# Per-block copy of the first expert weights: from VectorE to a DMA within SBUF issued by SyncE, two buffers to eight

## The diff under test

The copy of the first weights is taken from VectorE's program. SyncE issues it as a DMA from `w1_sb` to `block_w1`, behind the load of the same block's rows. Each block's buffer now comes from a ring of eight, with a semaphore of its own. SyncE reads the experts' numbers into registers, four at a time, and so waits for `experts_known` before its first block.

```diff
-        block_w1 = [sb(f"block_w1_{n}", [P, H + HC])[:, :] for n in range(2)]
+        block_w1 = [sb(f"block_w1_{n}", [P, H + HC])[:, :] for n in range(RING)]
...
-        b_w1 = sem("b_w1")
+        b_w1 = [sem(f"b_w1_{n}") for n in range(RING)]
...
+            sp.wait_ge(experts_in, 16 * (2 + 2 * HC))
+            sp.wait_ge(experts_known, 16)
+
-            def load_block(a, n, _):
+            def load_block(a, n, experts):
                 free = number(a, n) + 1 - RING
                 wait(sp, b_done, free)
                 wait(sp, b_token, free)
                 rows = table_blocks[bass.ds(number(a, n), 1), :, :].rearrange("n p c -> p (n c)")
                 sp.dma_start(block_in[a % RING], rows).then_inc(b_in[a % RING], 16)
-
-            blocks(sp, load_block)
+                wait(sp, b_relu, free)
+                sp.dma_start(block_w1[a % RING], w1_sb[:, bass.ds(experts[3], 1), :].rearrange("p a h -> p (a h)"))\
+                  .then_inc(b_w1[a % RING], 16)
+
+            blocks(sp, load_block, mybir.EngineType.SP)
...
-            def weights_of(a, n, expert):
-
-                wait(dve, b_relu, number(a, n) - 1)
-                dve.tensor_copy(block_w1[a % 2], w1_sb[:, bass.ds(expert, 1), :].rearrange("p a h -> p (a h)"))\
-                   .then_inc(b_w1, 1)
-
...
             def block_step(a, n, experts):
-                weights_of(a, n, experts[3])
                 if a > 2:
                     output_of(a - 3, n, experts[0])
...
-                                          ACT.Relu, bias=block_w1[a % 2][:, H + c:H + c + 1])
+                                          ACT.Relu, bias=block_w1[a % RING][:, H + c:H + c + 1])
...
-                pe.wait_ge(b_w1, t + 1)
+                pe.wait_ge(b_w1[a % RING], 16 * (uses(a, n) + 1))
                 wait(pe, b_relu, t - 1)
                 for c in range(HC):
-                    last = pe.matmul(ps_up(a)[:, c * P:(c + 1) * P], block_w1[a % 2][:, c * P:(c + 1) * P],
+                    last = pe.matmul(ps_up(a)[:, c * P:(c + 1) * P], block_w1[a % RING][:, c * P:(c + 1) * P],
                                      block_T[a % 2], start=True, stop=True)
```

## The computation

```python
x = x + attention(layernorm(x), Wq, Wk, Wv)                # 4 x 1024 x 128
n = layernorm(x)
scores = softmax(n @ w_router + b_router)                  # 8 experts
idx, prob = argmax(scores), max(scores)
h = relu(n @ w1[idx] + b1[idx])                            # 128 -> 256
x = x + prob * (h @ w2[idx] + b2[idx])                     # 256 -> 128
```

## Where the time went without the edit

| | before |
|---|---|
| median of three runs | 257.84 us |
| the profiled execution: its time, its span | 257.6 us, 255.9 us |
| PE, DVE, ACT, POOL busy | 212.3, 145.7, 131.5, 107.1 us |
| copies of the first weights on DVE (L669) | 39, 13.0 us busy, 335 ns each |
| scatters of the block outputs on POOL (L440) | 39, 38.0 us busy, 975 ns each |
| loads of blocks (SyncE's queue) | 39, 130.0 KB each, 2.3 us to landing |
| DMA busy, slices 31 to 38 of 40, in tenths | 2 5 4 6 6 5 6 4 |

### Its profile

How to read it: one execution, slowest core, us unless ns; L and a number is a source line. 1 busy time by engine, 2 the same in 40 slices (tenths; PEclk the granted TensorE clock), 3 DMA queues, 4 the chain that set the end, 5 groups by cost and what they waited for, 6 DMA issues and landing times.

```text
span 255.9 us, 4389 instructions
## 1 busy us (share of the span) xinstructions
PE 212.3 (83%) x1110; PEld 159.7 (62%) x1110; DVE 145.7 (57%) x573; ACT 131.5 (51%) x372; POOL 107.1 (42%) x188
## 2 busy tenths in 40 slices
PE   5746999999999999999999999913187999898800
PEld 5614765767667676666667675512186999897700
DVE  3548253565957948947839645180601787676700
ACT  2533365576576574765564663513003787767600
POOL 4850200501363362350530713607260577777770
PEclk9995799999999999999999999995569999999985
DMA  4999920000010020020010110201125466564100
GB/s 123 308 368 386 318 84 1 1 0 3 0 51 34 3 73 12 0 83 4 14 69 3 42 42 3 81 6 42 42 83 158 123 178 167 151 181 142 56 4 0
DMA packets 17661, 21.97 MB, mean 86 GB/s; under 512 B 4465, under 2 KB 13940, under 8 KB 17636
## 3 DMA queue, kind: packets, MB, share of 16 engines
q1 hardware_dynamic: 13572, 10.13, 15.0%
q0 software_dynamic: 4064, 11.56, 12.2%
HBM read 10.12 MB, written 12.01 MB: 86 GB/s over the span
## 4 chain that ended last, share of the span: by engine, by line
PE 65%; DVE 11%; DMA 6%; issue 5%; POOL 4%; ACT 4%; SPq 1%; POOLq 1%; DVEq 0%; ACTq 0%
PE ps_u L941 20%; PE ps_t L930 16%; PE ps_s L910 5%; PE ps_s L1041 5%; PE ps_t L1050 5%; DMA out<-block_out,block_token 3%; PE ps_m L964 3%; PE ps_s L949 2%; PE ps_m L867 2%; PE ps_m L958 2%; DMA x_all<-in_L_attn_x 1%; DVE stats L457 1%; POOL rstd L341 1%; POOL out L440 1%; DMA expert_rows<-pay,position 1%
## 5 line engine op out<-in xcount | busy, mean ns | idle before, releaser
L930 PE MATMUL ps_t<-qT,keysT 128*128 128x512 f32 x192 | 74.8, 505 | 0.3 <-DVE keysT L483 0.3
L941 PE MATMUL ps_u<-probsT,xn 128*128 128x512 f32 x128 | 65.7, 596 | 0.0
L738 ACT ACTIVATE probsT<-ps_t 128x512 f32<-128x512 f32 x64 | 38.3, 598 | 47.0 <-PE ps_t L930 46.1
L930 PEld LDWEIGHTS ps_t<-qT,keysT 128*128 128x128 f32 x192 | 36.4, 193 | 28.0 <-issue 18.9
L440 POOL DMA_INDIRECT out<-block_out,block_token x39 | 38.0, 975 | 21.0 <-ACT block_token L831 11.9
L339 POOL TENSOR_SCALAR rstd<-mv 128x4 f32<-128x4 f32 x16 | 4.1, 256 | 97.3 <-DVE mv L461 97.2
L516 DVE TENSOR_REDUCE neg_max<-ps_s 128x1 f32<-128x1024 f32 x32 | 38.2, 1213 | 7.6 <-PE ps_s L910 7.6
L415 POOL DMA_INDIRECT expert_rows<-pay,position x32 | 32.2, 1008 | 17.8 <-issue 13.1
L839 ACT ACTIVATE hiddenT<-ps_s,block_w 128x128 f32<-128x128 f32 x78 | 24.5, 366 | 5.3 <-PE ps_s L1041 3.6
L1041 PE MATMUL ps_s<-block_T,block_w 128*128 128x128 f32 x156 | 24.7, 281 | 1.9 <-ACT block_T L826 1.9
L941 PEld LDWEIGHTS ps_u<-probsT,xn 128*128 128x128 f32 x128 | 23.0, 189 | 4.7 <-issue 1.0
(11 more groups left out here) (120 smaller groups left out, 295.3 us busy)
## 6 DMA issues: line engine op xcount, KB each, us to landing
block_in<-expert_rows SPq DMA_DIRECT2D x39, 130.0 KB, 2.3
expert_rows<-pad_rows POOLq DMA_DIRECT2D x1, 2600.0 KB, 21.0
expert_rows<-pad_rows POOLq DMA_DIRECT2D x1, 2470.0 KB, 14.0
w_sb<-in_L_ffn_w SPq DMA_DIRECT2D x1, 1024.0 KB, 10.1
w_sb<-in_L_ffn_w SPq DMA_DIRECT2D x2, 512.0 KB, 18.3
out<-block_out,block_token POOLq DMA_INDIRECT x39
x_all<-in_L_attn_x SPq DMA_DIRECT2D x2, 256.0 KB, 3.0
b_rep<-in_L_ffn_b SPq DMA_DIRECT2D x1, 512.0 KB, 7.3
```

What stands on the lines that cost most here:

```text
L738: act.activation(probsT[:, n % RING_P, :], ps_t[c % 2][:, :], ACT.Exp).then_inc(exp_ready, 1)
L930: last = pe.matmul(ps_t[c % 2][:, :], keysT[:, kh, at:at + P], qT[:, p % 3, qh, :], start=(n == 0), stop=(n == 2))
L941: pe.matmul(ps_u[:, :], xn[:, (p // PER_BATCH) * KC + c, :], probsT[:, n % RING_P, :], start=(c == 0), stop=(c == KC - 1)).then_inc(mixed, 1)
```

## On the chip

Slower: a run takes 3.0% more time than it did.

| | before | after |
|---|---|---|
| median of the runs | 257.88 us (257.36 to 258.07) | 265.59 us (264.94 to 266.36) |
| ratio, 95% interval | | 1.0303 (1.0276 to 1.033) |
| profiled execution: time, span | 257.6, 255.9 us | 265.43, 263.7 us |
| first and last scatter on GpSimd start at | 199.98, 248.62 us | 203.75, 256.44 us |
| last load of a block issued at | 235.3 us | 248.19 us |

The change costs 7.7 us (265.59 - 257.88), as much as the last scatter moved: 256.44 - 248.62 = 7.8 us. Of this, 3.8 us (203.75 - 199.98) were lost before the first scatter, and 4.0 us between the first and the last: 52.7 us (256.44 - 203.75) against 48.6.

What follows compares the result with a forecast made beforehand. The prediction took GpSimd's scatters, 1.28 us apart, to bound the kernel from its first block output on. It added 3.0 us for a later first scatter and 0.3 us for a bubble to 257.84: 261.1 us, range 259.6 to 265.5.

Steps and rivals of the forecast that it cites:

- the term for the late start: Before the first scatter: SyncE waits for the list, loads go out 2.0 us later, first scatter 3.0 us later, near 203.0.
- the term for what follows the first scatter: Between first and last scatter: the same 48.6 us as before, with 0.3 us added for a bubble.
- GpSimd binds from its first scatter on, as before: Experts' part: 39 scatters stay 1.28 us apart, 48.6 us in all, if SyncE's work per block stays under 1.28 us.
- The 0.47 us: SyncE's block loads: time of one DMA issue, taken as 3.32 / 7; two issues a block make 0.95 us.
- a bubble behind the start: GpSimd's stretch after the late first scatter: an allowance of 0.3 us added to the sum.
- only VectorE waited for the list before: Start of the blocks before the change: SyncE issued block 0's rows at 193.13; VectorE's first copy started at 195.17.
- The DMA queues take the extra 132 KB a block: Experts' part: the DMA queues, half busy in this stretch, carry the added copies; a condition for keeping the 48.6 us.
- What leaves VectorE is off the path: Experts' part: the 39 copies, 13.0 us of VectorE's busy time, are off the path; they gate at most block 0.

## Review

### Why the prediction was wrong

The forecast was 261.1 us, range 259.6 to 265.5; measured were 265.59 us. The kernel got slower, as forecast, but the forecast was too small by 4.5 us. Of these, 0.6 us are missing from the term for the late start, and most of the rest from the term for what follows the first scatter: 0.3 us were put there and 4.0 lost.

**The main cause.** SyncE, which loads the blocks, no longer runs ahead of the rest of the experts' part. Each block costs it two DMA issues, and every fourth block a read of the experts' numbers: 5.18 us for four blocks, 1.30 us each, and with its long issues 1.40 us on average, while GpSimd, the pacer before, needs 1.28. That it is the issues, and what they cost, was shown from two sides. With the copies cut to an eighth of their bytes the kernel took 265.82 us, as slow as with whole ones; with the copies of every second block back on VectorE it took 262.00 us, and the time from GpSimd's first to its last scatter fell from 52.69 to 48.69 us, the 48.64 of before. So some 4.0 of the 7.7 us are SyncE's stream and 3.6 the late start.

**The step that failed: GpSimd binds from its first scatter on, as before.** The prediction took over the 48.6 us from the kernel before on the condition that SyncE's two issues a block, 0.95 us and register work, stay under 1.28 us. This step failed. The 0.47 us came from seven like loads in a row. Alternating with a copy, a load took 0.53 us and a copy 0.49, with about 0.1 us of semaphore and address work ahead of each: 1.26 us, and 1.30 with the reads. The prediction named more than 1.28 us as a danger, and put only 0.3 us on a bubble behind the start.

**A pacer without slack loses every stall.** At 5.18 us for four blocks, 38 steps would have been 49.2 us; SyncE took 53.0. Of the rest, 3.8 us, three issues of 1.20, 1.62 and 1.49 us instead of about 0.5 make 2.8. What GpSimd met first was something else at the same three places: rows whose load had been issued ahead of the long issue landed 3.8, 3.6 and 4.4 us later, where the median is 2.7. Its gaps behind them make 2.2 of the 4.0 us. The last of them ended at 244.89, and from there GpSimd went on at 1.28 us to its last scatter, at 256.44. Without that last late landing the end would have moved by some 0.4 us only, as an estimate from the rows says: a later load, issued at 245.87 and transposed at 248.11, would have held a later scatter at about 250.95 (2.84 us on, as from 242.05 to 244.89), and it stood at 251.34. In the kernel before, one load took 0.90 us to issue and one landing 3.4 us, and neither cost anything, since SyncE waited 25.1 us at the ring. In the windows around the three long issues the profile has one packet of 16 KB each on an instruction queue (kind: packets, MB, share of 16 engines):

```profile
q8 instruction: 1, 0.02, 2.8%
```

That is the changed kernel's us 223 to 226, around the issue at 224.25. The packet, the long issue and the late landing stand together in time; which of them causes which was not tried. The Trainium skill, "Runtime: NRT & Kernel Launch", section "Instruction fetch mechanics", says that a sequencer fetches its instructions in blocks of 16 KiB by a DMA queue of its own, and that the cost of a block boundary is mostly hidden. The size agrees with the trace; if the fetch is what makes these issues long, about 1 us each is not hidden here.

**The late start: right in kind, 0.6 us too small.** The prediction had SyncE's first load 2.0 us later, because it must wait for the list, and the first scatter 3.0 us later, because the rows of block 2 are the fifth issue. The trace has the first load 2.0 us later (195.15 against 193.13) and the first scatter 3.6 us later, counted from the last table writes. Missing was TensorE's clock: idle for 2.7 us before block 0, it was granted 0.50 in us 198 to 200, and four matmuls took 1.06 us, against 0.61 at 1.00. The two levels are 1.2 and 2.4 GHz. With 22 more idle transposes ahead of block 0 the clock stayed at 1.00 there and the first scatter came 1.05 us earlier, but the kernel took 266.22 us. Its clock fell a little later, to 0.84 in us 203.6 to 214, behind another wait for rows, and SyncE's stream of loads was as long as without them, 53.1 against 53.0 us; so this run shows what the clock does to the first scatter and not what it does to the total. With the wait and the register reads alone the kernel took 260.53 us, 2.4 us above before, and its first scatter came 1.9 us later. The prediction also has it that only VectorE waited for the list before; TensorE's program waits for it too, ahead of its first transpose (195.27), which changes nothing in the sum.

**The DMA queues take the extra 132 KB a block: right.** With the same traffic put on the kernel before, in half as many issues, the kernel took 258.97 us, 0.85 us above before, at a DMA share of 0.82, and GpSimd's scatters stood as close as before (48.85 against 48.64 us).

**What leaves VectorE is off the path: right, as far as the runs show.** VectorE's busy time fell by 9.4 us (145.7 to 136.3 us), and GpSimd's steps of 1.28 us did not become shorter in any of the runs.

The Trainium skill, "DMA: Bandwidth & Descriptors", section "Issuing engines are not separate DMA queues", calls the sequencer's time to start a DMA "usually small relative to the DMA itself". Here too it is small beside the landing, 0.5 against 2.7 us. But landings overlap and issues don't.

### What to carry to other kernels

Before giving a queue one more transfer a step, add up what its issuing engine does in a step (each issue as it stands between unlike neighbours, address work, register reads) and compare that with the step of the present pacer, not with the landing or the bytes. If the two come close (here 1.30 against 1.28 us), count the rare long issues and late landings too: with no loads ahead, nothing absorbs them. A wait ahead of the first transfer of a phase is paid once, and again in the clock of an engine that it leaves idle.

### What the runs showed of the hardware that was not expected

An issue's time on SyncE hardly depends on the size of the transfer: 0.49 us for 128 partitions of 1,032 bytes, 0.53 us for 16, 0.61 us for twice the bytes of the first. It depends on what went just before: 0.32 us for a load of rows behind a pause, 0.42 us right behind another load (at 193.65 before the change), 0.53 us behind a copy. And the 16 DMA engines carried 246 GB/s at a busy share of 0.82 without holding up a kernel whose loads are issued early enough.
